# Moving the previous unit's tail behind the second score group in an attention loop

### What does this kernel compute?

```python
# layer 0: causal attention, 8 query heads on 2 kv heads, head_dim 128, T = 2048
q = (x @ wq).reshape(Bq, Tq, N_KV, N_REP, HEAD_DIM)
k = jnp.einsum('bkhl,ld->bkhd', (x @ wk_down)..., wk_up)   # v likewise
scores = jnp.einsum('bqhrd,bkhd->bhrqk', q, k) * scale      # causal mask
probs = jax.nn.softmax(scores, axis=-1)
y = jnp.einsum('bhrqk,bkhd->bqhrd', probs, v)
x = _layernorm(x + y @ wo)
# then 6 nodes, each a full (not causal) attention with 8 heads of 128
for c in range(6):
    q = ew[c, 0] * (nodes[in_q] @ We[eq] + be[eq])          # k, v likewise
    qh, kh, vh = q @ wq, k @ wk, v @ wv                     # 8 heads of 128
    scores = jnp.einsum('bqhd,bkhd->bhqk', qh, kh) / sqrt(dh)
    ctx = jnp.einsum('bhqk,bkhd->bqhd', softmax(scores), vh)
    nodes[c] = act_w[c] * (ctx @ wo) + q
x = _layernorm(x + _layernorm(nodes[5], ln_g, ln_b))
```

### What does the change do?

The previous unit's tail is emitted after the second score group instead of before it, wherever a unit has three or more groups. Units with two groups, or one, keep their order.

```diff
@@ attn_unit
             emit_scores(0)
-            if ngrp > 1 and prev_tail is not None:
+            if ngrp == 2 and prev_tail is not None:
                 prev_tail()
             if ngrp > 1:
                 emit_scores(1)
+            if ngrp >= 3 and prev_tail is not None:
+                prev_tail()
             if prev_finish is not None:
                 prev_finish()
             if ngrp > 1:
                 emit_pv_quad(0)
```

### What does the profiler show before the change?

One profiled execution on the slowest core, in us unless ns is written; L12 is line 12 of the kernel. 1 busy time (PEld: TensorE's weight loads), 2 busy tenths in 40 slices (PEclk: granted clock), 3 DMA queues, 4 the chain that ended last, 5 costly groups with the idle time before them and its releaser, 6 DMA issues.

```text
span 7772.0 us, 67350 instructions; the slowest of 8 cores (7744.4 to 7772.0 us)
## 1 busy us (share of the span) xinstructions
PE 5674.2 (73%) x22250; PEld 2145.7 (28%) x22250; DVE 1746.1 (22%) x2473; ACT 2453.5 (32%) x2040; POOL 59.1 (1%) x71
## 2 busy tenths in 40 slices
PE   6456668777796778877778967779777789656654
PEld 3112123222342223332223422224322234212211
DVE  3432222111113112141112231111311112332233
ACT  1123302444123442114441124431144521224322
POOL 0000000000000000000000000000000000000000
PEclk9667778899897999978889978999889999778777
DMA  3010032000320012310003300023200023000000
GB/s 82 11 29 26 19 90 33 17 11 11 71 55 17 11 22 44 89 36 17 11 11 82 76 17 11 11 49 76 54 15 13 11 60 90 13 18 10 27 27 22
DMA packets 148339, 271.72 MB, mean 35 GB/s; under 512 B 5216, under 2 KB 54688, under 8 KB 148022
## 3 DMA queue, kind: packets, MB, share of 16 engines
q0 software_dynamic: 69680, 111.42, 8.6%
q10 hardware_dynamic: 64928, 113.25, 4.5%
q1 hardware_dynamic: 13414, 42.76, 1.6%
HBM read 286.55 MB, written 67.11 MB: 46 GB/s over the span
## 4 chain that ended last, share of the span: by engine, by line
PE 54%; ACT 21%; DVE 11%; issue 8%; DMA 5%; DVEq 1%; ACTq 0%; SPq 0%; POOLq 0%
PE psS L57 26%; PE psA L57 21%; ACT Dm L57 16%; ACT rowb L57 4%; PE psY L57 4%; PE psM L57 3%; DVE LNw L57 3%; DVE Dm L57 3%; DVE rowb L57 2%; DVE psS L57 1%; DMA A<-nsc 1%; DMA x1w<-x 1%; DVE mask_sb L57 1%; DVE x1w L57 1%; DMA B<-x1b 1%
## 5 line engine op out<-in xcount | busy, mean ns | idle before, releaser
L57 ACT ACTIVATE Dm<-psS,negC 128x2048 bf16<-128x2048 f32 x848 | 1668.2, 1967 | 2112.7 <-PE psS L57 1915.0
L57 PE MATMUL psS<-A,B 128*128 128x512 bf16 x3392 | 947.3, 403 | 402.4 <-ACT Dm L57 378.8
L57 DVE CAST mask_sb<-rowb 1x512 bf16<-1x512 f32 x192 | 79.7, 415 | 2930.8 <-ACT rowb L57 2930.8
L57 PE MATMUL psA<-Dm,Wb 128*128 128x512 bf16 (+1 forms) x2624 | 662.2, 410 | 87.8 <-DVE Dm L57 82.9
L57 PE MATMUL psY<-Dm,Cv 128*128 128x512 bf16 x1696 | 516.1, 434 | 265.6 <-DVE Dm L57 220.1
L57 PE MATMUL psA<-Dm,Cv 128*128 128x512 bf16 x1696 | 499.9, 423 | 264.7 <-DVE Dm L57 220.8
L57 PE MATMUL psM<-Dm,on_b 128*1 128x512 bf16 x1808 | 550.7, 424 | 159.7 <-ACT Dm L57 154.2
L57 PEld LDWEIGHTS psS<-A,B 128*128 128x128 bf16 x3392 | 320.7, 99 | 1040.1 <-issue 902.3
L57 PE MATMUL psS<-Dm,Wb 128*128 128x512 bf16 (+1 forms) x2624 | 593.1, 379 | 0.0
L57 PE MATMUL psA<-Dm,on_b 128*1 128x512 bf16 (+1 forms) x1712 | 493.1, 414 | 8.0 <-DVE Dm L57 8.0
L57 PE MATMUL psA<-A,Wb 128*128 128x512 bf16 x1280 | 309.9, 398 | 155.3 <-DMA A<-nsc 89.7
(11 more groups left out here) (115 smaller groups left out, 3689.5 us busy)
## 6 DMA issues: line engine op xcount, KB each, us to landing
A<-nsc ACTq DMA_DIRECT2D x18, 2048.0 KB, 15.0
Wb<-ffn_We POOLq DMA_DIRECT2D x15, 2048.0 KB, 16.3
qsp<-Dm SPq DMA_DIRECT2D x6, 4096.0 KB, 25.3
Dm<-qsp ACTq DMA_DIRECT2D x24, 1024.0 KB, 6.6
nsc<-x1w POOLq DMA_DIRECT2D x20, 1024.0 KB, 11.3
x1w<-x ACTq DMA_DIRECT2D x32, 512.0 KB, 3.2
B<-x1b ACTq DMA_DIRECT2D x8, 2048.0 KB, 20.4
Wb<-ffn_Wv POOLq DMA_DIRECT2D x6, 2048.0 KB, 20.9
```

The lines of the kernel that those rows point to most:

```text
L57: r = f(*a, **k)
```

### How fast was the old version?

| What | Value |
|---|---|
| time, median of 2 runs | 7973.69 us (7931.99 to 8015.38) |
| profiled execution, its own time | 7773.1 us |
| span of its slowest core | 7772.0 us (8 cores: 7744.4 to 7772.0) |
| busy TensorE matmul, VectorE, ScalarE | 73%, 22%, 32% |
| mean granted TensorE clock, slowest core | 0.850 |
| granted clock in node attention, 3760 to 4060 us | 0.89 |
| chain that ended last | PE 54%, ACT 21%, DVE 11%, issue 8%, DMA 5% |

### What happened to the run time?

Slower: a run takes 11.2% more time than it did.

| | Before | After |
|---|---|---|
| median of all runs | 7921.11 us (10 runs, 7764.41 to 8015.38) | 8676.85 us (11 runs, 8611.22 to 8875.43) |
| ratio to before | | 1.1121, 95% interval 1.1071 to 1.117 |
| profiled execution, span of its slowest core | 7772.0 us | 8772.0 us |
| mean granted clock of that core | 0.850 | 0.790 |

Some executions of any of these kernels take some per cent longer at a lower granted clock on one die or both, the ratios leave them out, and the profiled execution after is one of them, so that its span lies 1000 us above the one before. In a second profile of the changed kernel the cores of die 1 had spans of 8593.7 to 8620.1 us at a granted clock of 0.809 to 0.814, against die 1's median of 7754.9 us before.

A forecast was written before the change was run, and what follows sets the result against it. It took a unit to be bound by the first quad's wait for the bank VectorE frees behind the previous unit's logarithm; 557 us delay plus 78 us half clock, about 635 us on 7974, set slightly lower at 8570 us, between 8380 and 8800.

The forecast's parts named there:

- What bounds a unit: Node attention: the first quad's wait for the bank VectorE frees ends last, 2.58 us before one quad, 220.1 us over half the units.
- The delay of 3.57 us: Units with a finish inside: logarithm waits for the second exponential, so logarithm, first quad and third scores come 3.57 us later.
- The clock term: TensorE, idle more: more of the second scores and the tail's quad run at half clock, 0.5 us a unit, 78 us.
- Only units with a finish inside them pay: 6 of 8 units per block, in 24 node blocks and 2 causal ones: 156 units pay, 557 us in all.
- 557: Total in us forecast for the 3.57 us delay over the 156 units with a finish inside them.
- The strongest rival: Quad's wait is not for the finish; second exponential starts 0.12 us sooner in 182 units, 7950 us; within 2% had chance 0.03.

### Why the direction was right and the size too small

A unit here is one head of one block of 512 queries. Its tail is its last quad of probability-times-value matmuls with the logarithm, small exponential and cast of its row sums, emitted inside the next head; its finish is the broadcast and the multiply that frees its PSUM bank, emitted inside the head after that. The prediction was 8570 us on 7974 us, 7.5% more, with 8800 us as its upper bound; the measured ratio was 1.1121, which on 7974 us would be 8868 us.

**The main cause.** The change makes the kernel 11.2% slower because it delays the logarithm of the previous head's row sums, and everything that frees a PSUM bank stands behind that logarithm. The first probability-times-value quad of a head needs the bank of the head two before. VectorE frees it with a multiply, but its program puts the previous head's cast, which needs the logarithm and the small exponential, ahead of that multiply. With the tail moved behind the second scores, the logarithm starts 6.22 instead of 2.06 us after the head's first exponential, the way from it to the quad stays at 3.98 us, and the third exponential starts 15.55 instead of 10.56 us after the first. In the 156 units with both a tail and a finish inside (144 of the nodes, 12 of the causal stage, taken as the same; those 12 in fact went from 12.64 to 18.27 us, some 8 us more in all) that is 156 x 4.99 = 778 us. The second head of each of 26 blocks adds 16.05 - 13.56 = 2.49 us, 65 us. The sum of 843 us stands against about 871 measured (0.1121 x 7770 us). With the finish emitted ahead of the tail in the changed kernel, and nothing else changed but one wait that this needs, the ratio to before fell from 1.1121 to 0.9933: the late logarithm then delays no quad. And with ScalarE's order alone changed, the second head of each block, which waits for no bank, had its logarithm 3.29 us later and still took 13.56 us, as before.

**What bounds a unit: right.** The prediction read the quad's wait for VectorE as the one that ends last, and followed it back through the cast to the logarithm. The 3.96 us from logarithm to quad that it carried over unchanged was measured unchanged, 3.98 us in every kernel that keeps VectorE's order but the one with extra matmuls, where it is 4.00.

**The delay of 3.57 us: right, a little long.** It counted on the logarithm waiting for the second exponential. With that order alone changed on ScalarE the logarithm came 5.36 - 2.06 = 3.30 us later and the kernel took 1.0714 of before. The missing 0.27 us are from its using 1.46 us from the start of the second scores to their exponential, the time of the first scores of its one unit; for the second scores it is 1.17 to 1.18 where they run at full clock.

**The clock term, "an estimated 0.5 us a unit, 78 us": the step that failed.** This is what the prediction added for more matmuls running at half clock. It measured about 1.7 us a unit. The delay of the logarithm is 4.16 us and not 3.30, because it waits for the tail's quad, which now follows 2.27 us of idle TensorE and often runs at half clock: 0.86 us, and in 140 of the 192 node units TensorE releases the logarithm, against 24 before. The unit's own quad begins at half clock in all units instead of 71%, and quad to third exponential grew by 5.34 - 4.51 = 0.83 us. Together 1.69 us, 156 x 1.69 = 264 us where 78 were set down. With 12 useless matmuls put into each unit's idle times the ratio fell from 1.1121 to 1.0735, 300 us back: the logarithm stood at 5.37 us again and quad to third exponential at 4.47, so the 1.69 us are the clock's. With 515 us (156 x 3.30), 264 us and the 65 us of the next paragraph in the places of 557 and 78, the sum is 844. The prediction also took 39 us off its own sum, 8609 us, because one execution before had begun lower; that widened the miss.

**"Only units with a finish inside them pay": wrong.** The second head of a block has no bank to wait for, but two quads in a row on TensorE between its second and third scores: 65 us that were in no term. The logarithm and small exponential, now between the second and third big exponentials, are not the cause: with ScalarE's order alone changed the second head took 13.56 us, as before; with TensorE's alone it took 17.60.

**The strongest rival, that the quad really waits for something else: wrong.** It gave 7950 us. Once the multiply came ahead of the cast, the quad's wait was gone: the psY half of the quads had 66.8 us of idle time before them instead of 360.9.

**What the prediction did not ask.** It treated the bank's wait as given and not as an order of emission that could be had otherwise. That wait costs even in the kernel before: with the finish ahead of the tail and the tail in its old place, the kernel took 7281 us against 7768, 0.937, and 7.24 us from first to third exponential instead of 10.56. And against that kernel the move of the tail costs another 0.9933 - 0.937 = 5.6% of the time before, with no bank waited for. The second scores must wait for the first exponential in either order, since there is one score buffer; the tail's quad before them fills that wait, and behind them it does not.

### What carries over to other kernels?

When work of one iteration is emitted inside the next, follow each engine's queue past the operation that moves: a logarithm 3.29 us late cost nothing in the heads that wait for no bank, but in the others a multiply queued behind its cast held a bank that the next matmuls needed. Before moving an operation later, ask what it was filling. Here eight matmuls filled the wait for an exponential, and taking them from there cost 5.6% of the time before even where no bank was waited for. And price idle time on TensorE with the half clock that follows it: here it lengthened both the quad ahead of the logarithm (0.86 us) and the stretch behind the wait (0.83 us).

### What did the runs show of the hardware?

TensorE came back at half clock after short gaps. In the change, after 2.27 us without a matmul and the four second scores, the tail's quad took over 1.8 us for its four matmuls, instead of 1.03, in 44% of the units. With ScalarE's order alone changed that quad fills the gap, and it ran at full clock in all of them. The unit's own quad began at half clock in 71% of the units before, behind a gap of 2.59 us in the mean, and in every one in the change, behind 3.90 us. More than one gap lies in each unit, so these runs don't say what a single one does.

The granted clock over node attention was 0.82 in the change (5300 to 5600 us) and 0.92 in 4200 to 4440 us of the run with extra matmuls, whose ratio was lower for all its added work; with the finish ahead in the kernel before, it was 0.97 in 3600 to 3790 us. Over all 24 blocks of the nodes it was 0.91 before, 0.82 in the change, 0.91 with the extra matmuls and 0.98 with the finish ahead in the kernel before.

The Trainium skill, in "TensorE: Matmul & The Clock Gate", Part 1, says that "the default state is throttled, and activity releases the throttle". By that rule matmuls that compute nothing should bring the clock up, and this case's runs agree: with 12 of them a unit the granted clock rose from 0.82 to 0.92 in these stretches, and the kernel took 300 us less.
